# VectorE's order in the expert stage: two low halves ahead of both evictions

## The chip, the cores and the metric

One NeuronCore of a Trainium2 chip runs the whole program. The metric is the device time of one execution in microseconds (us); the time given is the median of several runs, and one execution was taken by the hardware profiler.

## The reference

A decoder layer on 32 sequences of 128 tokens with 256 features: block attention, a gated cross attention, and a layer of experts. Only the last bears on the change:

```python
logits = hidden_states @ router_w + router_b
probs = jax.nn.softmax(logits, axis=-1)
topw, topi = jax.lax.top_k(probs, 4)
topw = topw / jnp.sum(topw, axis=-1, keepdims=True)
...
def body(acc, expert):
    w1e, b1e, w2e, b2e, ce = expert
    hmid = jax.nn.gelu(x @ w1e + b1e, approximate=False)
    return (acc + (hmid @ w2e + b2e) * ce[:, None], None)
```

There are 16 experts with an inner layer of 512, and each of the 4096 tokens goes to 4 of them. The kernel computes only those: each token's normalised row is written four times to a table in memory, sorted by expert, with its weights and its token number beside it.

## The kernel before

Each engine has its own instruction stream, written out by hand; counting semaphores join them. The attention stage takes the first 158 us, the cross attention with routing goes to about 470 us, and the expert stage follows.

The expert stage runs over tiles of 256 rows of one expert (two blocks of 128). How many tiles an expert has comes from the routing at run time, so each engine has a loop over experts (`expert`), a first tile, and a loop over further tiles (`tile`). Products are in fp32r, split in a high and a low part, three products for each: hi x hi, hi x lo, lo x hi (`products`, L1231).

For tile i the engines do this:

- SyncE loads the next rows (`xt_rows`, L520) and their metadata (`xt_meta`: weights and token numbers, L523), the second only after VectorE has copied the earlier metadata out.
- TensorE (`tile`, `ups`, `downs`, `turn`): the up products of tile i for inner quarters 0 and 1; the down products of tile i-1, block 0, with quarters 0 and 1; the up product 2; the transposes of the rows of tile i+1 (L1418); the down products with quarters 2 and 3; the up product 3; and the down products of block 1 of tile i-1. The down products of a block begin with a bias matmul (L1440), which waits for `h_lo[0]` (low half 0 of the same tile) in block 0, and in both blocks for `y_out`, the eviction of the same block of the tile before, which empties the bank. Quarters 2 and 3 wait for `h_lo[2]` and `h_lo[3]`.
- ScalarE: the gelu of each quarter (`hidden`, L1166), the high part of the next rows (`rows`, L1159), and then the four high halves of the inner layer (`high_half`, L1173, which signals `gelu[m]`).
- VectorE (`tile`): the low part of the next rows (`rows`, e_xl, L936); for the inner layer of tile i four low halves (`low_half`, e_hl, L942), each e_h minus its high half; the evictions of the two blocks of tile i-1 (`evict`): a copy of the row numbers (e_idx, L949) and the product of the result by its weights (e_y, L950); and the copies of the metadata (`meta`, L927 and L929). In the first tile of experts 1 to 13 it ends with `split_w`, the low parts of the weights of the expert after next (L765).
- GpSimd (`add`): for each block a short `tick` (L612) and an indirect DMA (L613) that adds the rows of e_y to the output. In the first tile of an expert it waits first until all earlier adds have landed, since the same token can occur in two experts.

An eviction waits for two things: for its products (`summed[k]`), and for the landing of the add that still reads e_y[k] and e_idx[k], that of the same block one tile earlier:

```python
def evict(i, e, k):
    dve.wait_ge(summed[k].sem, summed[k].at(i))
    dve.wait_ge(added[k].sem, added[k].at(i))
```

The order of VectorE's tile is the order in which the code is written; nothing reorders it.

Of the kernel before, what the change touches and what calls it, by code (L numbers as in the profile page):

```python
# [102 lines left out]
def has(t):  # L103

    return not (isinstance(t, int) and t < 0)
# [36 lines left out]
def decoder_layer(nc, x, ctx_t, w_qk_t, w_v_t, w_o_t, gate_w_t, gate_b, gn_w, gn_b,  # L142
                  router_w, router_b, w1, b1, w2, b2, consts, row_ids, out):
    stack = ExitStack()
    with stack:
# [492 lines left out]
        def _(dve):  # L638
# [117 lines left out]
            def split_w(e, u, quarter):  # L756

                at = slice(quarter * WN // 4, (quarter + 1) * WN // 4)
                dve.wait_ge(w_hi_s.sem, w_hi_s.at(e, quarter + 1))
                if quarter == 0:  # L760
                    dve.tensor_copy(b2_r[u][0:1, :], b2_in[:, u % 2])
                if quarter == 1:
                    dve.wait_ge(w_lo_s.sem, w_lo_s.at(e, 1))
                    dve.tensor_tensor(b2_r[u][32:33, :], b2_in[:, u % 2], b2_r[u][0:1, :].bitcast(F32), ALU.subtract)
                dve.tensor_tensor(w_lo[u][:, at], w_in[:, u % 2, at], w_hi[u][:, at].bitcast(F32), ALU.subtract  # L765
                                  ).then_inc(w_lo_s.sem, 1)
# [155 lines left out]
            def meta(i):  # L922

                dve.wait_ge(ld_meta.sem, ld_meta.at(i))
                if has(i - 2):
                    dve.wait_ge(y_out.sem, y_out.at(i))
                dve.tensor_copy(e_wt[:, bass.ds(i % 2, 1)].rearrange("p a k e -> p (a k) e"),  # L927
                                xt_meta[:, :, 0:EXPERTS])
                dve.tensor_copy(e_id[:, bass.ds(i % 2, 1)].rearrange("p a k -> p (a k)"),  # L929
                                xt_meta[:, :, EXPERTS].bitcast(U32)).then_inc(rows_meta.sem, 1)  # L930

            def rows(i):

                dve.wait_ge(rows_hi.sem, rows_hi.at(i))
                now = bass.ds(i % 2, 1)
                dve.tensor_tensor(e_xl[:, now].rearrange("p a c r -> p (a c) r"), ps_x,  # L936
                                  e_xh[:, now].rearrange("p a c r -> p (a c) r").bitcast(F32), ALU.subtract).then_inc(rows_lo.sem, 1)

            def low_half(i, m):

                dve.wait_ge(gelu[m].sem, gelu[m].at(i))
                dve.tensor_tensor(e_hl[:, m], e_h[:, m], e_hh[:, m].bitcast(F32), ALU.subtract  # L942
                                  ).then_inc(h_lo[m].sem, 1)
# [5 lines that stand above are left out]
                dve.tensor_copy(e_idx[k][:], e_id[:, bass.ds(i % 2, 1), k])  # L949
                dve.tensor_scalar(e_y[k][:], ps_y[k], e_wt[:, bass.ds(i % 2, 1), k, bass.ds(e, 1)].rearrange(  # L950
                    "p a b -> p (a b)"), None, ALU.mult).then_inc(y_out.sem, 1)

            def tile(i, e, e_before, split=None):

                rows(i + 1)
                if has(i - 1):
                    evict(i - 1, e_before, 0)
                low_half(i, 0)
                low_half(i, 1)
                if has(i - 1):  # L960
                    evict(i - 1, e_before, 1)
                meta(i + 1)
                low_half(i, 2)
                low_half(i, 3)
                if split:
                    for quarter in range(4):
                        split_w(*split, quarter)

            def expert(e, u, first, end, splits):

                splits = splits and not (isinstance(e, int) and e == 0)
                tile(first, e, e - 1, (e + 2, (u + 2) % 4) if splits else None)
                with dve.If(end > first + 1):
                    with dve.Fori(first + 1, end) as i:
                        tile(i, e, e)
# [541 lines left out]
```

## Time and profile before

| what | us |
|---|---|
| median of 3 runs | 991.93 (991.79 to 992.97) |
| the profiled execution | 993.94 |
| its span in the profile | 992.2 |
| TensorE busy in the span | 909.6 (92%) |
| VectorE busy | 650.2 (66%) |
| ScalarE busy | 598.6 (60%) |
| GpSimd busy | 435.5 (44%) |

The chain of work that ended last goes through TensorE for 64% of the span, and for 8% through the landings of the adds to the output. The page counts 144 of these adds, two for each tile, and 14 loads of an expert's weights by ScalarE's queue. The granted clock of TensorE has a mean of 0.96 of full speed. The engines' busy times overlap, so a share near 100% on TensorE says that the others matter only where they make it wait, or where they come after its last product.

### The profile page before, as it was taken

The numbers are of one execution on the slowest core, as the hardware profiler recorded it, in microseconds if no ns is written. First come the engines' busy times: TensorE is split into PE (matmuls) and PEld (weight loads), VectorE is DVE, ScalarE is ACT, GpSimd is POOL, SyncE is SP. The second block draws the span as 40 slices with busy tenths as digits, with TensorE's granted clock in tenths as the row PEclk, the third lists the DMA queues.
The fourth block names the chain that finished last, engine by engine and source line by source line (L and its number), as shares of the span: only waits on it lengthen the run. The fifth ranks groups of instructions, "written<-read, shape, count | busy, mean of one in ns | idle before, by whom it ended". The sixth has DMA issues, their size and how long they took to land.

```text
span 992.2 us, 26389 instructions
## 1 busy us (share of the span) xinstructions
PE 909.6 (92%) x7049; PEld 854.8 (86%) x7050; DVE 650.2 (66%) x2054; ACT 598.6 (60%) x1724; POOL 435.5 (44%) x593
## 2 busy tenths in 40 slices
PE   9999969999999999982869799979999999799995
PEld 6999958888888889871768799979999989799995
DVE  6777746888888888874255565556565565375553
ACT  4555536777767777762545566557665666475662
POOL 3111100255455455456134355544555555355555
PEclk9999988999999999985788999999999999999998
DMA  6400001243333333324466645665564765645554
GB/s 200 133 0 0 1 24 47 68 146 109 104 112 107 101 109 113 107 88 156 135 150 135 166 75 89 114 116 120 90 142 78 151 129 90 144 73 93 87 88 56
DMA packets 114737, 100.35 MB, mean 101 GB/s; under 512 B 31152, under 2 KB 106048, under 8 KB 114688
## 3 DMA queue, kind: packets, MB, share of 16 engines
q0 software_dynamic: 26976, 38.03, 21.4%
q1 hardware_dynamic: 76484, 47.07, 17.5%
q10 hardware_dynamic: 11228, 14.70, 4.5%
q8 instruction: 19, 0.31, 0.1%
q14 instruction: 30, 0.25, 0.1%
HBM read 52.82 MB, written 46.92 MB: 101 GB/s over the span
## 4 chain that ended last, share of the span: by engine, by line
PE 64%; DVE 9%; DMA 9%; issue 6%; ACT 3%; DVEq 3%; POOL 2%; SPq 1%; ACTq 1%; POOLq 0%
PE psum L1231 36%; DMA out_rows<-e_y,e_idx 8%; PE psum L1376 5%; PE psum L1372 3%; PE psum L1352 3%; PE psum L1418 2%; PE psum L1329 2%; PE psum L1325 2%; DVE w_parts L765 1%; PE psum L1296 1%; PE psum L1358 1%; DVE e_y L950 1%; PE psum L1340 1%; PE psum L1327 1%; PE psum L1241 1%
## 5 line engine op out<-in xcount | busy, mean ns | idle before, releaser
L1231 PE MATMUL psum<-e_xh,w_parts 128*128 (+1 forms) x1152 | 248.8, 289 | 28.1 <-DVE e_xl L936 20.1
L613 POOL DMA_INDIRECT out_rows<-e_y,e_idx x144 | 237.2, 1647 | 59.4 <-issue 56.5
L1231 PEld LDWEIGHTS psum<-e_xh,w_parts 128*128 128x128 f32 x1152 | 197.7, 195 | 31.8 <-issue 31.8
L1231 PE MATMUL psum<-w_parts,e_hh 128*128 128x256 f32 x1152 | 218.9, 285 | 1.3 <-DVE e_hl L942 1.3
L1166 ACT ACTIVATE e_h<-psum,e_b 128x256 f32<-128x256 f32 x288 | 133.1, 475 | 132.5 <-PE psum L1231 116.2
L1231 PEld LDWEIGHTS psum<-w_parts,e_hh 128*128 128x128 f32 x1152 | 177.0, 190 | 2.2 <-DVE e_hl L942 2.1
L1231 PE MATMUL psum<-e_xl,w_parts 128*128 (+1 forms) x576 | 165.1, 287 | 0.0
L1231 PE MATMUL psum<-w_parts,e_hl 128*128 128x256 f32 x576 | 161.0, 279 | 0.0
L600 POOL DMA_INDIRECT routed_rows<-pay,r_dst x128 | 125.4, 980 | 45.5 <-issue 44.6
L936 DVE TENSOR_TENSOR e_xl<-psum,e_xh 128x512 f32 (+1 forms) x73 | 50.4, 691 | 139.8 <-ACT e_xh L1159 139.8
L612 POOL TENSOR_TENSOR tick<-half 1x1 f32 (+1 forms) x144 | 43.3, 300 | 198.9 <-DVE e_y L950 178.7
L942 DVE TENSOR_TENSOR e_hl<-e_h,e_hh 128x256 fp32r<-128x256 f32 x288 | 109.6, 421 | 13.1 <-ACT e_hh L1173 13.0
L1376 PE MATMUL psum<-x_qt,c_x 128*128 128x128 f32 x512 | 115.1, 317 | 0.0
L1231 PEld LDWEIGHTS psum<-e_xl,w_parts 128*128 128x128 f32 x576 | 112.3, 195 | 0.0
L1231 PEld LDWEIGHTS psum<-w_parts,e_hl 128*128 128x128 f32 x576 | 109.0, 189 | 0.0
L1173 ACT CAST e_hh<-e_h 128x256 fp32r<-128x256 f32 x288 | 104.2, 408 | 3.5 <-issue 0.2
L1372 PE MATMUL psum<-v_c,x_c 128*128 128x33 f32 x512 | 82.0, 244 | 0.4 <-DVE x_c L849 0.2
L1372 PEld LDWEIGHTS psum<-v_c,x_c 128*128 128x128 f32 x512 | 77.6, 192 | 1.2 <-DVE x_c L849 0.3
L1376 PEld LDWEIGHTS psum<-x_qt,c_x 128*128 128x128 f32 x512 | 78.4, 195 | 0.0
L950 DVE TENSOR_SCALAR e_y<-psum,e_wt 128x256 f32<-128x256 f32 x144 | 69.1, 480 | 0.8 <-issue 0.4
L1418 PE MATMUL psum<-cst,xt_rows 128*128 128x128 f32 x292 | 44.8, 277 | 15.6 <-DMA xt_rows<-routed_rows 15.6
L1159 ACT CAST e_xh<-psum 128x512 f32 (+1 forms) x73 | 42.9, 587 | 24.9 <-PE psum L1418 20.7
(198 smaller groups left out, 1823.0 us busy)
## 6 DMA issues: line engine op xcount, KB each, us to landing
xt_rows<-routed_rows SPq DMA_DIRECT2D x73, 256.0 KB
w_in<-w ACTq DMA_DIRECT2D x28, 512.0 KB
routed_rows<-pad SPq DMA_DIRECT2D x16, 288.0 KB, 2.9
res<-x SPq DMA_DIRECT2D x16, 256.0 KB, 2.8
c_t<-ctx_t SPq DMA_DIRECT2D x32, 128.0 KB
c_x<-ctx_t SPq DMA_DIRECT2D x128, 32.0 KB
out_rows<-res SPq DMA_DIRECT2D x32, 128.0 KB
xt_meta<-routed_rows SPq DMA_DIRECT2D x73, 32.0 KB
```

What stands on the lines that cost most here:

```text
L600: pool.indirect_dma_start(routed, bass.IndirectOffsetOnAxis(ap=r_dst[:, slot, k:k + 1], axis=0), pay[:, slot, :], None).then_inc(scatter[s ...
L612: pool.tensor_tensor(tick[0:1, bass.ds(BLOCKS * i + k, 1)], half[0:1, 0:1], half[0:1, 0:1], ALU.add)
L613: pool.indirect_dma_start(out, bass.IndirectOffsetOnAxis(ap=e_idx[k][:], axis=0), e_y[k][:], None, compute_op=ALU.add).then_inc(added[k].s ...
L936: dve.tensor_tensor(e_xl[:, now].rearrange("p a c r -> p (a c) r"), ps_x, e_xh[:, now].rearrange("p a c r -> p (a c) r").bitcast(F32), ALU ...
L942: dve.tensor_tensor(e_hl[:, m], e_h[:, m], e_hh[:, m].bitcast(F32), ALU.subtract).then_inc(h_lo[m].sem, 1)
L950: dve.tensor_scalar(e_y[k][:], ps_y[k], e_wt[:, bass.ds(i % 2, 1), k, bass.ds(e, 1)].rearrange("p a b -> p (a b)"), None, ALU.mult).then_i ...
L1166: act.activation(e_h[:, m], ps_hid[m], ACT.Gelu, bias=e_b1[:, m:m + 1]).then_inc(hidden_s[m].sem, 1)
L1173: act.copy(e_hh[:, m], e_h[:, m]).then_inc(gelu[m].sem, 1)
L1231: mm = pe.matmul(out_, a, b, start=(first and n == 0), stop=(last and n == len(todo) - 1))
L1372: mm = pe.matmul(ps_h[u][:, h], x_c[:, h], v_c[:, u, h], start=True, stop=True)
L1376: mm = pe.matmul(ps_s[:, h], c_x[:, v, h // 4, h % 4], x_qt[:, v, h // 4], start=True, stop=True)
L1418: mm = pe.transpose(ps_x[:, c, k * P:(k + 1) * P], xt_rows[:, k, c * P:(c + 1) * P], ident)
```

## The change

In VectorE's tile the eviction of block 0 of the neighbouring tile moves from before the low halves 0 and 1 to behind them, so that both evictions stand together. Nothing else is changed; the lines below move up by one.

```diff
             def tile(i, e, e_before, split=None):

                 rows(i + 1)
-                if has(i - 1):
-                    evict(i - 1, e_before, 0)
                 low_half(i, 0)
                 low_half(i, 1)
                 if has(i - 1):
+                    evict(i - 1, e_before, 0)
                     evict(i - 1, e_before, 1)
                 meta(i + 1)
                 low_half(i, 2)
```

VectorE's instructions in the loop over an expert's further tiles, before. In brackets stand the semaphores for which a row waits: gelu0 is the high half 0, summed0 the products of block 0, added0 the landing of the add of block 0, down3 the last products of block 1.

```order
L936 TENSOR_TENSOR e_xl<-psum,e_xh 128x512
L948 ISA [waits summed0]
L949 ISA [waits added0]
L949 COPY e_idx<-e_id 128x1
L950 ISA
L950 TENSOR_SCALAR e_y<-psum,e_wt 128x256
L942 TENSOR_TENSOR e_hl<-e_h,e_hh 128x256 [waits gelu0]
L942 TENSOR_TENSOR e_hl<-e_h,e_hh 128x256 [waits gelu1]
L949 ISA [waits added1,down3]
L949 COPY e_idx<-e_id 128x1
L950 ISA
L950 TENSOR_SCALAR e_y<-psum,e_wt 128x256
```

The same place in the changed kernel:

```order
L936 TENSOR_TENSOR e_xl<-psum,e_xh 128x512
L942 TENSOR_TENSOR e_hl<-e_h,e_hh 128x256 [waits gelu0]
L942 TENSOR_TENSOR e_hl<-e_h,e_hh 128x256 [waits gelu1]
L948 ISA [waits summed0]
L949 ISA [waits added0]
L949 COPY e_idx<-e_id 128x1
L950 ISA
L950 TENSOR_SCALAR e_y<-psum,e_wt 128x256
L949 ISA [waits added1,down3]
L949 COPY e_idx<-e_id 128x1
L950 ISA
L950 TENSOR_SCALAR e_y<-psum,e_wt 128x256
```

The two low halves with their waits for gelu0 and gelu1 stand ahead of the waits for summed0 and added0; the second eviction follows the first directly.

In the first tile of an expert that splits weights, the rows behind the evictions on VectorE, the same in both kernels:

```order
L927 COPY e_wt<-xt_meta 128x32
L929 ISA
L929 COPY e_id<-xt_meta 128x2
L942 TENSOR_TENSOR e_hl<-e_h,e_hh 128x256 [waits gelu2]
L942 TENSOR_TENSOR e_hl<-e_h,e_hh 128x256 [waits gelu3]
L761 CAST b_r<-b_in 1x256 [waits w_hi_s]
L765 TENSOR_TENSOR w_parts<-w_in,w_parts 128x512
```

Nothing moved here; the metadata copies, the low halves 2 and 3 and the split are behind both evictions before and after.

TensorE, the rows of a tile that wait for VectorE's low halves and evictions, the same in both kernels:

```order
L1439 ISA [waits h_lo0]
L1440 MATMUL psum<-b_r,ones_r 128x256 [waits y_out]
...
L1231 MATMUL psum<-w_parts,e_hh 128x256 [waits h_lo1]
...
L1418 MATMUL psum<-cst,xt_rows 128x128 [waits rows_lo,ld_rows]
...
L1231 MATMUL psum<-w_parts,e_hh 128x256 [waits h_lo2]
...
L1231 MATMUL psum<-w_parts,e_hh 128x256 [waits h_lo3]
```

No row moved on TensorE; its bias matmul waits for the low half 0 and for the eviction of block 0, whichever comes last.

## Rows read from the trace of the kernel before

**Rows 1.** The expert stage's stretch: us; busy (count) of PE, PEld, DVE, ACT, POOL; clock; DMA

```profile
470.00:992.00 522.00, 473.28 (x3892) 466.89 (x3892) 289.73 (x873) 307.52 (x718) 261.12 (x288) 0.96 0.58 111
```

**Rows 2.** Waits of TensorE in the expert stage: us in total, times, longest us

```profile
PE psum L1231 <- DVE e_xl L936: 20.1, 10, 5.4
PE psum L1440 <- DVE e_hl L942: 1.8, 2, 1.3
```

**Rows 3.** Waits of VectorE in the expert stage, same columns

```profile
DVE e_idx L949 <- DMA out_rows<-e_y,e_idx: 54.8, 57, 2.8
```

**Rows 4.** Timeline of VectorE, an undisturbed tile: start, us, engine, line, op, [idle before, releaser]

```profile
602.36 0.14 DVE L949 COPY e_idx<-e_id 128x1 uint32 x1
602.42 0.47 DVE L950 TENSOR_SCALAR e_y<-psum,e_wt 128x256 f32<-128x256 f32 x1
603.17 0.78 DVE L942 TENSOR_TENSOR e_hl<-e_h,e_hh 128x256 fp32r<-128x256 f32 x2 [0.28 <-ACT e_hh L1173]
603.87 0.15 DVE L949 COPY e_idx<-e_id 128x1 uint32 x1
604.61 0.27 DVE L927 COPY e_wt<-xt_meta 128x32 f32 x1
604.82 0.76 DVE L942 TENSOR_TENSOR e_hl<-e_h,e_hh 128x256 fp32r<-128x256 f32 x2
...
610.19 0.15 DVE L949 COPY e_idx<-e_id 128x1 uint32 x1
```

**Rows 5.** Timeline of TensorE, the same tile

```profile
604.97 0.28 PE L1440 MATMUL psum<-b_r,ones_r 128*128 128x256 f32 x1
...
606.83 0.48 PE L1231 MATMUL psum<-w_parts,e_hh 128*128 128x256 f32 x2
```

**Rows 6.** Timeline of GpSimd, the two adds of the same tile

```profile
603.73 1.66 POOL L613 DMA_INDIRECT out_rows<-e_y,e_idx  x1 [0.47 <-issue]
...
605.69 1.56 POOL L613 DMA_INDIRECT out_rows<-e_y,e_idx  x1 [0.24 <-issue]
```

**Rows 7.** Timeline of VectorE: a second eviction after an expert's start; evictions far from one

```profile
752.78 0.15 DVE L949 COPY e_idx<-e_id 128x1 uint32 x1 [1.13 <-DMA out_rows<-e_y,e_idx]
...
913.13 0.14 DVE L949 COPY e_idx<-e_id 128x1 uint32 x1
...
922.07 0.15 DVE L949 COPY e_idx<-e_id 128x1 uint32 x1 [1.02 <-DMA out_rows<-e_y,e_idx]
...
925.77 0.14 DVE L949 COPY e_idx<-e_id 128x1 uint32 x1
...
934.67 0.15 DVE L949 COPY e_idx<-e_id 128x1 uint32 x1 [0.98 <-DMA out_rows<-e_y,e_idx]
```

**Rows 8.** Timeline of GpSimd: the adds of an expert's first tile, and two second adds

```profile
746.24 1.56 POOL L613 DMA_INDIRECT out_rows<-e_y,e_idx  x1 [0.46 <-DVE e_y L950]
...
748.11 1.56 POOL L613 DMA_INDIRECT out_rows<-e_y,e_idx  x1 [0.24 <-issue]
...
917.52 1.72 POOL L613 DMA_INDIRECT out_rows<-e_y,e_idx  x1 [0.46 <-issue]
...
929.63 1.71 POOL L613 DMA_INDIRECT out_rows<-e_y,e_idx  x1 [0.46 <-issue]
```

**Rows 9.** Timeline of SyncE's DMA queue: the load of a row tile

```profile
930.75 0.37 SPq L520 DMA_DIRECT2D xt_rows<-routed_rows  x1
```

**Rows 10.** Timeline of TensorE: a bias matmul that waited

```profile
559.78 0.38 PE L1440 MATMUL psum<-b_r,ones_r 128*128 128x256 f32 x1 [1.32 <-DVE e_hl L942]
```

**Rows 11.** Timeline of ScalarE: the high halves in an expert of one tile

```profile
508.34 1.34 ACT L1173 CAST e_hh<-e_h 128x256 fp32r<-128x256 f32 x4
```

**Rows 12.** Timeline of GpSimd: the adds before the last two

```profile
977.72 1.66 POOL L613 DMA_INDIRECT out_rows<-e_y,e_idx  x1 [0.48 <-issue]
...
979.80 1.72 POOL L613 DMA_INDIRECT out_rows<-e_y,e_idx  x1 [0.36 <-issue]
```

**Rows 13.** Timeline of VectorE: the last eviction

```profile
983.90 0.15 DVE L949 COPY e_idx<-e_id 128x1 uint32 x1 [1.51 <-DMA out_rows<-e_y,e_idx]
```

## The prediction

> **What bounds the kernel now.** I began with the stretches by stage: the expert stage is the last 522 us of the 992.2 us span, and TensorE is busy in 473 of them [rows 1]. Then the waits: the reader is to see how little of TensorE's idle time belongs to the low halves. It waits 20.1 us for the row tiles' low part e_xl, and 1.8 us, two times, at the bias matmul of the down products (L1440) for e_hl [rows 2]. VectorE in turn waits 54.8 us, 57 times, for the landing of an earlier add before it copies the indices (L949) [rows 3]. So the question is what the moved instructions do to those landings.
>
> Next, one undisturbed tile on the timeline. I count from the start of its first index copy, 602.36 [rows 4]. The first eviction runs at 0 to 0.53. The low halves 0 and 1 start at 0.81: VectorE stood idle 0.28 us before, since ScalarE's high half 0 was not there. The second eviction's index copy starts at 1.51, the metadata copy at 2.25, the low halves 2 and 3 at 2.46. TensorE's bias matmul, which needs low half 0 and also the first eviction, runs at 2.61, and the products with low half 2 start at 4.47 [rows 5]. GpSimd starts the two adds at 1.37 and 3.33 [rows 6], and the tile's period is 6.32 us: 913.13 to 925.77 is two tiles [rows 7]. The page's 144 evictions are 72 tiles, and 72 x 6.32 is 455 us: the undisturbed tile is TensorE's own time.
>
> **Plain tiles.** Low halves 0 and 1 can't start before 0.81, where they start now, because ScalarE sets that. They end at 1.6, and both evictions come behind them: the first at about 1.5 (now 0), its product done at 2.1; the second, with nothing between, at about 2.1 (now 1.5). The moved instructions are the same in number and length, so VectorE's sum does not change. Everything that they feed moves:
> - The bias matmul has the first eviction at 2.1 and wants it at 2.61 [rows 5]: 0.5 us of slack where 2.1 us were. Cost nothing, with 0.5 us for cover.
> - The first add starts at 1.5 + 1.37 = 2.9. GpSimd generates the adds one behind the other, 1.96 us apart in this tile [rows 6] and 1.87 us apart in 746.24 to 748.11 [rows 8]. So the second add starts at 2.9 + 1.9 = 4.8 instead of 3.3: 1.5 us later, although its own eviction is only 0.6 us later. That is the price of having both evictions together.
> - The next tile's second eviction waits for that landing. Where the second add started at 3.33, it had landed before 7.83 (610.19 in the trace, no wait). In other tiles of the same length the second add starts at 3.86 to 4.39 (929.63 and 917.52 [rows 8]), and the eviction that waits for it comes at 8.90 and 8.94 (934.67 and 922.07 [rows 7]): the landing stays at one place while the start moves by half a microsecond. Between them SyncE issues the next row tile, at 4.98 (930.75 [rows 9]); I read it so that the add's packets get behind that load and land with its end. A start at 4.8 should then land at 8.9 to 9.3, the eviction at 2.6 to 3.0 of its tile.
> - Low half 2 is done 1.35 us after the second index copy (0.95 to its start [rows 4], 0.4 for itself), so at 3.95 to 4.35, and TensorE wants it at 4.47 [rows 5]. The second eviction may come at 3.05 (4.47 less 1.35 and some 0.07 for the signal). Cost 0 for the likely landing; nothing of the slack is left at its late end.
> - Bound above: if an add that starts at 4.8 takes 4.8 us, the eviction is at 9.6, that is 3.28 of a 6.32 us tile and 0.2 us past the slack, so each tile is 0.2 us longer. (4.8 is the mean of the two times from a second add's start to its eviction in rows 7 and 8, 4.55 and 5.04.) About 46 tiles (72 less two at each of 13 experts whose first tile also splits weights) make 9.2 us. Bound below: 0, as TensorE does not wait there now. I take 0, by the landings that stay in place, and keep 9.2 for the range.
>
> The metadata load on SyncE follows the metadata copy and is issued up to 1.6 us later, still ahead of the row load at 5.0, and is wanted a tile later: nothing.
>
> **A gain.** Where the first eviction waits for its add, the low halves no longer wait with it. But the bias matmul needs both. Now it is released by low half 0, about 0.93 us after the index copy starts (0.53 and 0.4); afterwards by the first eviction, 0.6 us after the same start. So each such stall gives 0.3 us back, not its length: 1.32 us at 559.78 [rows 10] is mostly the landing, and stays. The two waits of rows 2, and two more places for shorter ones: -1.2 us.
>
> **Starts of experts.** In an expert's first tile GpSimd holds its adds until all earlier ones have landed. Take 746.24 [rows 8]: it starts when the second add of the tile before is in. After the change that add starts some 0.3 us later, the pair follows it, and the second eviction of the next tile, at 752.78 now after a wait of 1.13 us [rows 7], comes 0.35 us later; low half 2 of that tile already is at TensorE's limit. Per expert between 0 (the landing is held by the 1 MB weight load that starts there) and 0.75 us (the pair of low halves, all of it, ahead of the evictions in the tiles in which the splits follow). I take 0.35 us for 13 experts: 4.5 us.
>
> **Experts of one tile.** There the chain runs through VectorE's own sequence. ScalarE's high halves begin at 508.34 [rows 11], so the first is there at 508.7, while VectorE is done with e_xl at 508.5: an idle quarter of a microsecond that an eviction fills now. 0.3 us at three places: 0.9 us.
>
> **The end.** Nothing hides this. In the tile before the last the first add starts at 977.72 and the second at 979.80 [rows 12], and the last eviction waits for it until 983.90 [rows 13]. With the low halves ahead, the first starts 1.6 us later, the second 1.5 us later, and the landing, the last eviction and the last add follow: +1.5 us.
>
> **Sum.** 0 - 1.2 + 4.5 + 0.9 + 1.5 = +5.7 us. The profiled execution took 993.94 us, its span 992.2; it becomes 999.6. The median of the runs is 991.93, 2.0 less than the profiled execution: 991.93 + 5.7 = 997.6 us.
>
> **A rule against it.** A first add's generation lies beside the metadata copies and low halves 2 and 3, a second add's beside nothing: 1.66 and 1.56 us [rows 6]. 0.1 us for the whole overlap. The Trainium skill, "SBUF — State Buffer", section "SBUF: two separate sides", says that such a copy locks GpSimd out of the port pair that they share, so that it cannot write the descriptors of its DMAs until the copy ends. By that rule the first add's generation would be longer by those instructions, and by the row it is not.
>
> **The rivals.**
> - *The second add becomes the bound in plain tiles.* For it: 4.55 and 5.04 us from start to eviction, and a start as late as 4.8 has no row. Against it: landings at a constant 8.9. Decides where the second eviction comes later than 3.05 in its tile. 997.6 + 9.2 = 1006.8.
> - *Landings at the expert starts are held by the weight loads, not by the adds.* Then 4.5 us fall away, and 991.93 - 1.2 + 0.9 + 1.5 = 993.1, no change that counts.
> - *Faster.* At a start of an expert the first eviction waits, then come the low halves (0.75 us), then the second eviction waits only 0.2 to 0.3 us more. If the landings don't move, the low halves lie inside the first wait, the second eviction, low halves 2 and 3 and the split come up to 0.3 us sooner, and that split is what TensorE waits for (e_xl, 20.1 us). 13 x 0.3 = 3.9; 991.93 - 3.9 - 1.2 + 1.5 = 988.3. Against it: the adds are later by rows 6, so landings that don't move need another cause.
> - *GpSimd stands still while VectorE copies.* If generation stopped for the metadata copies and the low halves, some 1.0 us [rows 4], the second add would start at 5.8, land 4.1 us later at the soonest (979.80 to 983.90), and the eviction be at 9.9, 0.5 past the slack: 46 x 0.5 is 23, 1020 us. The rule above would bring this; rows 6 price it at 0.1.
> - That the change doesn't do what it says I rule out: VectorE's sequence is as written. That the low halves come no earlier in a plain tile is part of the forecast.
>
> **Chances.** Forecast 0.54, bound in plain tiles 0.16, no change 0.17, faster 0.10, standstill 0.03. The forecast's own range is 994 to 1001. From 990.5 to 1006.8 the range takes in the forecast, the no-change case and the first rival, 0.87; a part of each lies outside. A measurement of this kernel tells about 0.2%, 2 us, from no change. Slower by more: the forecast but for a little, both slow rivals, 0.71. Within: 0.19. Faster: 0.10.
>
> **What would show it.** In a plain tile: low halves 0 and 1 directly after e_xl with the same short idle time; the second add 1.9 us after the first, starting 4.8 us after where the first index copy was; the second eviction still 2.5 to 3.1 into the old tile, the period 6.3 us. Wrong if the period of plain tiles is 6.4 us or more (first rival), if TensorE's wait for e_hl grows to more than 5 us, if the period after an expert's start does not grow, or if the last eviction is not 1.5 us later against the last products.

## The result and the profile after

| kernel | median us | runs |
|---|---|---|
| before | 992.45 | 991.79 to 994.47, 4 runs |
| changed | 1007.05 | 1005.58 to 1009.76, 4 runs |
| changed, on another occasion | 1002.54 | 1000.25 to 1004.74, 4 runs |
| before, beside that | 992.12 | 989.92 to 996.49, 17 runs |

The change makes the kernel slower: the ratio to before is 1.0144 (95% interval 1.0124 to 1.0163) the first time and 1.0103 (1.0072 to 1.0134) the second. The forecast of 997.6 us had the sign; its range, 990.5 to 1006.8 us, ended 0.25 us below the first median.

The profiled execution of the changed kernel took 1005.58 us, 11.6 us more than that of before. Its page:

```profile
span 1003.8 us, 26389 instructions
PE 915.1 (91%) x7049; PEld 855.6 (85%) x7050; DVE 656.5 (65%) x2054; ACT 596.4 (59%) x1724; POOL 424.4 (42%) x593
```

The waits of TensorE in the expert stage (total us, times, longest us) answer to rows 2:

```profile
PE psum L1230 <- DVE e_xl L936: 23.4, 13, 5.4
PE psum L1230 <- DVE e_hl L942: 4.0, 10, 0.8
PE psum L1439 <- DVE e_y L950: 1.3, 3, 0.8
```

Their sum was 23.2 us (with 1.3 us for the low halves at the products, L1231, which rows 2 leave out) and is 28.7, some 5 us more and less than the stage grew. TensorE's weight loads (PEld) have rows of their own, and there the low halves stand out; in before this one was 2.1 us, 4 times:

```profile
PEld psum L1230 <- DVE e_hl L942: 10.2, 24, 1.0
```

The same view of VectorE (rows 3) and of ScalarE:

```profile
DVE e_idx L949 <- DMA out_rows<-e_y,e_idx: 60.5, 62, 2.9
DVE e_hl L942 <- ACT e_hh L1172: 45.2, 64, 0.8
```

```profile
ACT e_h L1165 <- DVE e_hl L942: 52.5, 38, 2.4
```

In before, the wait of VectorE for ScalarE's high halves was 13.0 us, 46 times, and the last of these was 13.1 us, 13 times: ScalarE's gelu of an inner quarter waits until VectorE has taken the low half of the same quarter of the tile before. Now it waits 38 times.

One plain tile, on VectorE's timeline, to be laid beside rows 4:

```profile
609.98 0.69 DVE L936 TENSOR_TENSOR e_xl<-psum,e_xh 128x512 f32 x1 [0.94 <-ACT e_xh L1158]
611.44 0.78 DVE L942 TENSOR_TENSOR e_hl<-e_h,e_hh 128x256 fp32r<-128x256 f32 x2 [0.77 <-ACT e_hh L1172]
612.14 0.15 DVE L949 COPY e_idx<-e_id 128x1 uint32 x1
613.59 0.15 DVE L949 COPY e_idx<-e_id 128x1 uint32 x1 [0.81 <-DMA out_rows<-e_y,e_idx]
...
614.56 0.75 DVE L942 TENSOR_TENSOR e_hl<-e_h,e_hh 128x256 fp32r<-128x256 f32 x2
616.33 0.69 DVE L936 TENSOR_TENSOR e_xl<-psum,e_xh 128x512 f32 x1 [1.02 <-ACT e_xh L1158]
```

The first index copy of before stood 0.61 us behind the start of e_xl. I count from that place, 610.59 here, as the prediction does. The low halves 0 and 1 start at 0.85, where they started before (0.81); they are no earlier, and their wait for ScalarE, 0.28 us, is 0.77 us now because the eviction no longer fills it. The first eviction comes at 1.55, the second at 3.0, after a wait. GpSimd's adds of the tile before:

```profile
606.88 1.56 POOL L613 DMA_INDIRECT out_rows<-e_y,e_idx  x1 [0.47 <-issue]
...
608.77 1.70 POOL L613 DMA_INDIRECT out_rows<-e_y,e_idx  x1 [0.25 <-issue]
```

That tile's place is 603.86, so the second add starts at 4.9, and the eviction that waits for it follows 4.82 us later (613.59). TensorE, in the same tile and in the next:

```profile
608.01 0.60 PE L1417 MATMUL psum<-cst,xt_rows 128*128 128x128 f32 x4
608.75 0.50 PE L1230 MATMUL psum<-w_parts,e_hh 128*128 128x256 f32 x2
...
614.75 0.60 PE L1417 MATMUL psum<-cst,xt_rows 128*128 128x128 f32 x4
615.10 0.48 PE L1230 MATMUL psum<-w_parts,e_hh 128*128 128x256 f32 x2
```

The products with low half 2 follow the transposes after 0.74 us in one tile and after 0.35 us in the next; in before it was 0.35 us (606.48 to 606.83). The difference, 0.39 us, is the stall. The matmuls' rows in the view of waits don't count it, since the transposes' modelled end lies inside it; the weight load ahead of the product does:

```profile
608.75 0.30 PEld L1230 LDWEIGHTS psum<-w_parts,e_hh 128*128 128x128 f32 x2 [0.38 <-DVE e_hl L942]
```

A tile with the stall lasts 6.73 us (603.25 to 609.98), the next 6.35: the tile that was stretched gives the add that much more time. The second eviction was at 3.45 in the first of them (607.31) and at 3.00 in the next. So it goes tile by tile: what the second eviction is past 3.05, the end of the slack in the prediction, the tile is longer than 6.32 us, to within 0.1 us in nearly all of the 43 tiles counted below. These excesses add up to 7.8 us in the changed kernel (3.8 in its execution on the other occasion) and to 1.0 in before.

The other way to read it is a table of the starts of e_xl, at both ends of the stretches in which an expert has only further tiles:

| stretch (tiles) | before, us per tile | changed | changed, again |
|---|---|---|---|
| 10 | 6.32 | 6.46 | 6.45 |
| 8 | 6.30 | 6.63 | 6.43 |
| 6 | 6.34 | 6.52 | 6.45 |
| 5 | 6.36 | 6.47 | 6.40 |
| 14 | 6.39 | 6.52 | 6.43 |
| all 43, total over before | | +7.6 us | +3.9 us |
| the other tiles of the stage | | +4.4 | +3.3 |
| from the last e_xl to the last eviction | | +1.3 | +1.3 |

Plain tiles carry 7.6 of 13.2 us of the stage in the first profiled execution and 3.9 of 8.5 in the second. (In both the stage began 1.5 us earlier than in before, so 11.6 are left of the first.) The share that differs between the two occasions is mostly that of the plain tiles: the stall depends on when each add lands. Each column is one execution. That of before took 993.94 us, 1.5 more than its median, and the tiles around the starts of experts differ by some 3 us between two executions of one kernel (see -1.6 and -4.7 below), so the second row from the end is the least certain.

### The profile page after: what moved, and what is told of

Same layout as the page of the kernel before. It is cut to its first block, busy times and chain, and to the rows that moved or that the text cites. A ratio compares the mean times of both kernels' runs of the same rounds, so it can differ in the third digit from the quotient of the medians.

```text
span 1003.8 us, 26389 instructions
## 1 busy us (share of the span) xinstructions
PE 915.1 (91%) x7049; PEld 855.6 (85%) x7050; DVE 656.5 (65%) x2054; ACT 596.4 (59%) x1724; POOL 424.4 (42%) x593
## 4 chain that ended last, share of the span: by engine, by line
PE 52%; DMA 13%; DVE 11%; issue 9%; POOL 5%; ACT 4%; DVEq 3%; SPq 1%; POOLq 1%; ACTq 1%
PE psum L1230 25%; DMA out_rows<-e_y,e_idx 12%; PE psum L1375 5%; PE psum L1351 3%; PE psum L1371 3%; DVE e_y L950 2%; PE psum L1328 2%; PE psum L1324 2%; POOL out_rows L613 2%; DVE e_hl L942 2%; DVE w_parts L765 2%; POOL routed_rows L600 2%; PE psum L1295 1%; PE psum L1417 1%; PE psum L1357 1%
## 5 line engine op out<-in xcount | busy, mean ns | idle before, releaser
L613 POOL DMA_INDIRECT out_rows<-e_y,e_idx x144 | 230.7, 1602 | 53.1 <-issue 43.4
L1230 PEld LDWEIGHTS psum<-w_parts,e_hh 128*128 128x128 f32 x1152 | 177.3, 190 | 10.7 <-DVE e_hl L942 10.2
L612 POOL TENSOR_TENSOR tick<-half 1x1 f32 (+1 forms) x144 | 53.7, 373 | 229.5 <-DVE e_y L950 214.0
L949 DVE COPY e_idx<-e_id 128x1 uint32 x144 | 21.6, 150 | 60.7 <-DMA out_rows<-e_y,e_idx 60.5
```

Of the source, the lines that this page charges most:

```text
L612: pool.tensor_tensor(tick[0:1, bass.ds(BLOCKS * i + k, 1)], half[0:1, 0:1], half[0:1, 0:1], ALU.add)
L613: pool.indirect_dma_start(out, bass.IndirectOffsetOnAxis(ap=e_idx[k][:], axis=0), e_y[k][:], None, compute_op=ALU.add).then_inc(added[k].s ...
L1230: mm = pe.matmul(out_, a, b, start=(first and n == 0), stop=(last and n == len(todo) - 1))
```

## The experiments

**Is it the wait that stands ahead of low halves 2 and 3?** The changed kernel with the second eviction and the metadata copies behind them:

```diff
                 if has(i - 1):
                     evict(i - 1, e_before, 0)
-                    evict(i - 1, e_before, 1)
-                meta(i + 1)
                 low_half(i, 2)
                 low_half(i, 3)
+                if has(i - 1):
+                    evict(i - 1, e_before, 1)
+                meta(i + 1)
```

> The new order with one more move: low halves 0 and 1, first eviction, low halves 2 and 3, second eviction, metadata copies. My theory now: in the changed kernel the second add starts 4.9 us after the old place of the first index copy and takes 4.8 us to the waiting eviction; low halves 2 and 3 are queued behind that wait, come 0.4 us too late for TensorE in every second plain tile, and plain tiles cost 7.6 us of the 11.6 us between the two profiled executions. It expects that this kernel takes those back: plain tiles at 6.3 us, time 996 to 1000 us, TensorE never held at the product with low half 2, the second eviction still waiting. The rival, that the cost of a plain tile comes from the traffic of the two adds beside the row load or from the later metadata load, expects plain tiles at 6.5 us as in the changed kernel and 1005 to 1008 us, since the adds still start one behind the other and late.

998.29 us, 1.0057 of before (1.0039 to 1.0076). Plain tiles lie +0.6 us in total over before instead of +7.6, while the rest of the stage still costs 5.7 us and the end 1.2. The adds start as late as in the changed kernel (5.0 on the mean of the 43 plain tiles, as there) and the eviction follows after as long (4.7 us). Added up over the tiles, the second eviction is 7.5 us past 3.05, nearly as much as in the changed kernel, and costs 0.6. So late adds by themselves cost a plain tile next to nothing; what is queued behind them does. The rival falls, for plain tiles. The starts of experts keep their cost, and this run does not say why.

**The same move on the old order.** The first eviction stays ahead of the low halves, the second goes with the metadata behind all four.

```diff
                 rows(i + 1)
                 if has(i - 1):
                     evict(i - 1, e_before, 0)
                 low_half(i, 0)
                 low_half(i, 1)
-                if has(i - 1):
-                    evict(i - 1, e_before, 1)
-                meta(i + 1)
                 low_half(i, 2)
                 low_half(i, 3)
+                if has(i - 1):
+                    evict(i - 1, e_before, 1)
+                meta(i + 1)
```

> The order of before with only the second eviction and the metadata copies moved behind low halves 2 and 3; the first eviction stays ahead of the low halves. If what a low half waits behind is the whole matter, this kernel takes the second add's landing (54.8 us of waits, 57 times, in before) out of the way of the low halves and adds no delay to the first add: plain tiles 6.3 us, 1 to 3 us gained at the starts of experts, 989 to 992 us. The rival, that landings set the starts of experts whatever stands ahead of them, expects 992 to 993 us, no change, since the weight split is still behind both evictions.

990.91 us, 0.9981 (0.9966 to 0.9997). It was run again:

> The same kernel as in the run old_lows_before_second (order of before, second eviction and metadata behind all low halves), again, since its gain of 0.2% was at the edge of what can be told: 0.996 to 1.000 of before expected if the gain is real.

990.52 us, 0.9975 (0.9961 to 0.9989). The gain is small and there both times. This version beats both kernels. In its two profiled executions (992.08 and 987.74 us) plain tiles are as long as before (+0.3 and +0.1 us in all) and the others 1.6 and 4.7 us shorter: what there is of a gain lies around the starts of experts, as expected, though single executions do not give its size. ScalarE's wait for the low halves (13.1 us in before) fell; in the first of the two:

```profile
ACT e_h L1166 <- DVE e_hl L942: 3.3, 3, 1.4
```

**Which tiles pay?** The new order only in an expert's further tiles (calls in the loop get `ahead=True`), and only in its first tile:

```diff
-            def tile(i, e, e_before, split=None):
+            def tile(i, e, e_before, split=None, ahead=False):
                 rows(i + 1)
-                if has(i - 1):
+                if has(i - 1) and not ahead:
                     evict(i - 1, e_before, 0)
                 low_half(i, 0)
                 low_half(i, 1)
                 if has(i - 1):
+                    if ahead:
+                        evict(i - 1, e_before, 0)
                     evict(i - 1, e_before, 1)
```

> The new order only in an expert's further tiles, the old one in the first tile of each expert. If plain tiles carry the larger part, this costs 8 to 11 us over before (7.6 in plain tiles, 1.1 at the end, the rest where a first tile follows a further one), 1000 to 1003 us. The rival, that starts of experts carry it, expects at most 4 us, up to 996 us.

> The new order only in the first tile of each expert, the old one in the further tiles. If plain tiles carry the larger part, this costs 1 to 4 us over before, 993 to 996 us; the rival, that starts of experts carry it, expects 7 to 11 us, 999 to 1003 us. If both kernels of this pair together cost much less than the whole change (14.6 us), a late add needs both tiles in the new order.

1.0090 of before (1.0057 to 1.0123) with the further tiles, 1.0034 (1.0015 to 1.0052) with the first tiles. Together 1.24%, between the two measurements of the whole change, so the parts add up within what can be told. In the profiled executions the first has +4.9 us in plain tiles, none in the others and +1.2 at the end; the second -0.7, +3.8 and -0.1. Both kinds of tile pay, the further ones more.

In an expert of one tile the cost can be read off. In before, e_xl at 507.80 to the end of the last weight split at 514.45 took 6.65 us. In the changed kernel the same sequence, the timeline of VectorE:

```profile
506.85 0.69 DVE L936 TENSOR_TENSOR e_xl<-psum,e_xh 128x512 f32 x1 [3.96 <-ACT e_xh L1158]
507.84 0.76 DVE L942 TENSOR_TENSOR e_hl<-e_h,e_hh 128x256 fp32r<-128x256 f32 x2 [0.30 <-ACT e_hh L1172]
...
512.18 1.90 DVE L765 TENSOR_TENSOR w_parts<-w_in,w_parts 128x512 fp32r<-128x512 f32 x3
```

It ends at 514.08, after 7.23 us: 0.58 more. 0.30 of them are the wait for ScalarE's high half (rows 11); the rest is in small differences, among them low halves 2 and 3 (0.82 us for 0.75) and the cast of the biases (0.44 for 0.33). In an expert's first tile with an add in flight the second eviction waits besides (0.34 us at 677.55). How the whole cost around the starts of experts is made up was not taken further apart.

**The lateness of the second add alone.** VectorE's order is that of before; GpSimd does five short operations ahead of each second add.

```diff
                     pool.tensor_tensor(tick[0:1, bass.ds(BLOCKS * i + k, 1)], half[0:1, 0:1], half[0:1, 0:1], ALU.add)
+                    if k == 1:
+                        for c in range(5):
+                            pool.tensor_tensor(pause[0:1, bass.ds(5 * i + c, 1)], half[0:1, 0:1], half[0:1, 0:1],
+                                               ALU.add)
```

> VectorE's order is that of before; GpSimd alone is changed: five more ticks ahead of each second add, which put its start some 1 to 1.5 us later than 3.3 us after the first index copy. It takes the lateness of the second add by itself, with no moved eviction or low half. My theory (a second add this late runs beside the row load and takes 4.8 us to its eviction; low halves 2 and 3 stand behind that eviction) expects plain tiles at 6.4 to 6.6 us and 997 to 1006 us. A rival, that the order on VectorE costs by itself (short evictions in a row, low halves ahead), expects plain tiles at 6.32 us and 991 to 995 us.

1013.04 us, 1.0199 (1.0168 to 1.0230), more than I had expected. Plain tiles +8.5 us in all (6.57 us each in the stretch of 10), the others +9.0, the end +1.6. The rival, that VectorE's order costs by itself, expected 991 to 995 us: with no instruction of VectorE moved, a late second add is enough to bring the plain tiles' cost. (That the order adds nothing of its own there follows from `lows_before_second`, with 0.6 us, and not from this run.) Its timelines, VectorE and GpSimd:

```profile
954.37 0.14 DVE L954 COPY e_idx<-e_id 128x1 uint32 x1
...
960.67 0.14 DVE L954 COPY e_idx<-e_id 128x1 uint32 x1
...
963.82 0.15 DVE L954 COPY e_idx<-e_id 128x1 uint32 x1 [1.54 <-DMA out_rows<-e_y,e_idx]
```

```profile
958.17 1.26 POOL L616 TENSOR_TENSOR pause<-half 1x1 f32 x5
959.59 1.56 POOL L618 DMA_INDIRECT out_rows<-e_y,e_idx  x1 [0.16 <-issue]
```

The add starts at 5.22 of its tile and the eviction comes 4.23 us later, at 9.45. That contradicts the 4.8 us of my own expectation: over the 43 plain tiles the add starts at 5.6 on the mean and the eviction comes 4.15 us later; in the changed kernel it starts at 5.0 and the eviction comes 4.7 us later.

When the row load is issued tells these apart. In this tile SyncE issues it at 959.41, 0.18 us ahead of the add; in the tile of the changed kernel shown above at 609.61, 0.84 us behind it:

```profile
959.41 0.37 SPq L521 DMA_DIRECT2D xt_rows<-routed_rows  x1
```

```profile
609.61 0.37 SPq L520 DMA_DIRECT2D xt_rows<-routed_rows  x1
```

| row load issued, against the add's start | kernel | adds | to the eviction, us |
|---|---|---|---|
| ahead of it, or up to 0.06 us behind | late second add | 34 | 4.0 |
| 0.06 to 0.85 us behind | changed | 32 | 4.7 |
| 0.85 to 1.4 us behind | before | 18 | 4.9 |
| 0.85 to 1.4 us behind | late second add | 4 | 5.2 |

These are the second adds of plain tiles whose eviction waited for them. The table sorts what ran and changes nothing by itself; the next two kernels change the load.

**What makes the landing take 4.7 us?** Only the first 128 of the 256 rows of a tile are loaded, in the new order and in the old. Half of the rows' load is left out and nothing else.

```diff
-                sp.dma_start(xt_rows[:], from_[:, :, 0:DIM]).then_inc(ld_rows.sem, 16)
+                sp.dma_start(xt_rows[:, 0:1], from_[:, 0:1, 0:DIM]).then_inc(ld_rows.sem, 16)
```

> The changed kernel with only the first 128 rows of each row tile loaded (the rest of the row buffer stays as it was, so half of the rows are left out of the load; all products run as before). If the row load in flight is what makes a late second add take 4.8 us instead of about 4.1 (the figure where no row load was in flight, the last two tiles), the time from a second add's start to its eviction falls to 4.2 to 4.5 us, plain tiles go to 6.35 us or less, and the time falls by 5 to 9 us against the changed kernel. If the add takes 4.8 us by itself, plain tiles stay at 6.5 us.

> The kernel before with the same half load of rows. Plain tiles stay at 6.32 us, since TensorE sets them. If the row load delays the landings, the second eviction's waits for the add (54.8 us, 57 times) fall to less than half; if not they stay.

One execution each: 996.04 and 988.50 us, beside 992.44 for before. In the new order with half the load, VectorE and GpSimd:

```profile
959.71 0.15 DVE L949 COPY e_idx<-e_id 128x1 uint32 x1
...
960.69 0.15 DVE L949 COPY e_idx<-e_id 128x1 uint32 x1 [0.40 <-DMA out_rows<-e_y,e_idx]
```

```profile
956.68 1.56 POOL L613 DMA_INDIRECT out_rows<-e_y,e_idx  x1 [0.24 <-issue]
```

From the add's start to the eviction: 4.01 us here, 4.16 on the mean of the 43 plain tiles, against 4.7 with the whole load. The plain tiles' cost over before falls from 7.6 (3.9 the second time) to 1.3 us, or to 2.4 us over the old order with the same half load; the stretch of 10 tiles is at 6.34 us each. ScalarE's waits for the low halves go from 52.5 to 11.2 us. In the old order VectorE waits 26.9 us, 34 times, for the adds, instead of 54.8: 49%, just under the half that I had set. So the row load that is issued shortly behind a late add delays its landing by 0.5 to 0.7 us, and in most plain tiles that is the difference between a stall and none. The expert starts keep their cost (old against new order, half load: 4.4 us), as they should: the row load does not set them.

**A version that went wrong.** The faster order, with two quarters of the weight split ahead of the second eviction in an expert's first tile.

```diff
                 low_half(i, 2)
                 low_half(i, 3)
+                if split:
+                    for quarter in range(2):
+                        split_w(*split, quarter)
                 if has(i - 1):
                     evict(i - 1, e_before, 1)
                 meta(i + 1)
                 if split:
-                    for quarter in range(4):
+                    for quarter in range(2, 4):
                         split_w(*split, quarter)
```

> The faster order (first eviction, low halves 0 to 3, second eviction, metadata) with, in the first tile of an expert, two quarters of the weight split also ahead of the second eviction. If the wait for the second add's landing at the starts of experts still holds up the split, 2 to 4 us less than before, 988 to 991 us, and TensorE's wait for e_xl falls from 15.1 us. The rival, that the later second eviction delays the metadata and GpSimd's next adds by as much as the split gains, expects 991 to 994 us.

1008.94 us, 1.0172 (1.0149 to 1.0195). My expectation was wrong in its sign. The late second eviction makes the second add late, GpSimd holds the next tile's adds until it has landed, and the first eviction of the tile after waits in its turn, with the low halves behind it. VectorE's timeline:

```profile
691.43 0.69 DVE L936 TENSOR_TENSOR e_xl<-psum,e_xh 128x512 f32 x1 [0.73 <-ACT e_xh L1162]
694.72 0.15 DVE L949 COPY e_idx<-e_id 128x1 uint32 x1 [2.61 <-DMA out_rows<-e_y,e_idx]
694.93 0.48 DVE L950 TENSOR_SCALAR e_y<-psum,e_wt 128x256 f32<-128x256 f32 x1
695.33 1.42 DVE L942 TENSOR_TENSOR e_hl<-e_h,e_hh 128x256 fp32r<-128x256 f32 x4
```

Here the rival had named the mechanism, though not its size.

The changed kernel was run once more beside the last two kernels (the last two rows of the first table):

> The changed kernel on the same chip as the two others, for comparison: 1.012 to 1.017 of before, plain tiles near 6.5 us.

The ratio, 1.0103, lies under the 1.012 that I expected.

A second buffer for the evicted rows and their numbers, which would take the evictions' wait away, was not tried: the adds of two tiles would be in flight on one semaphore, and the choice of a semaphore by a tile's parity would need branches. How much a plain tile would gain by it is open.

## Why the prediction was wrong

- **The moves and their times: right.** Low halves no earlier in a plain tile (0.85 for 0.81), first eviction at 1.55 (forecast 1.5), adds 1.9 us apart, second add at 4.9 (forecast 4.8). The slack, up to 3.05 for the second eviction, is what the periods of the tiles show. Of the signs, the "same short idle time" ahead of the low halves was wrong (0.77 us for 0.28), since no eviction fills it.
- **The step that failed: "Cost 0 for the likely landing".** I read from rows 7 and 8 that an add which starts between 3.9 and 4.4 lands at one place, 8.9, because the row load holds it there, and carried that on to a start at 4.8. Two tiles carried it. The eviction came at 9.7 after the add of 608.77 (4.9 of its tile), and at 9.7 on the mean of the 43 plain tiles. That is 2.7 to 3.6 of its own tile in most of them, for a slack that ends at 3.05. Measured in place of 0: 7.6 us, and 3.9 us on the second occasion. The half load shows that the row load is what lengthens the landing; that part of the reading was right. What was not there is the fixed end: it is there for adds that start 0.7 to 1.1 us ahead of the load (evictions at 8.7 to 9.05 in nine tiles in a row of the stretch of 14 in before, for starts of 3.86 to 4.39), and the forecast used it for an add that starts 0.2 us ahead of the load.
- **The trace of before had such starts.** The rival's text says that a start as late as 4.8 "has no row". Before has four in a row at the head of the stretch of 14 tiles: 5.7, 6.2, 5.0 and 5.1 of their tiles. The second of them (the tile's place is 893.22) and its eviction:

```profile
899.43 1.56 POOL L613 DMA_INDIRECT out_rows<-e_y,e_idx  x1 [0.24 <-issue]
```

```profile
903.49 0.15 DVE L949 COPY e_idx<-e_id 128x1 uint32 x1 [0.46 <-DMA out_rows<-e_y,e_idx]
```

  The evictions come at 9.9, 10.3, 9.6 and 9.3, all behind 8.9, and the two tiles in which the first two of them lie last 6.85 and 6.71 us. These rows would have moved the weight to the first rival.
- **A second term put at nothing: the metadata load "still ahead of the row load at 5.0".** SyncE issues the two from one queue, and in the tile shown the metadata load, held by the late eviction, goes out at 4.7 (608.57) and the row load 1.04 us behind it, at 5.75. In the middle one of the 43 tiles the row load is at 5.4, where it was at 5.0. It can be a part of the cost and not the whole: six tiles of the changed kernel with their row load before 5.2 have the eviction at 9.45 on the mean, 27 with a later one at 9.66, and the slack ends at 9.37 (6.32 and 3.05).
- **The first rival was this case**, at 1006.8 us and a chance of 0.16. Its condition (a second eviction past 3.05) and its arithmetic (4.8 us from the start) are what the trace shows. It put 0.2 us on each of 46 tiles; measured are 0.18 and 0.09 on each of 43. It comes as 0.2 to 0.4 in every second tile, which I had not seen: a stretched tile gives the next add time. The end of the range was this rival's time with 0.23 rounded to 0.2; unrounded, 46 tiles give 10.6 us and 1008.2, so that the first median lies outside by less than that rounding.
- **The stall's second way in.** I had weighed low half 2 only against TensorE's products. ScalarE's gelu of quarter 2 also waits for it, since both use the same e_h, and it wants it about 0.15 us sooner (606.68 in the undisturbed tile of before, 606.83 for TensorE). The tiles grow only from 3.05 on, though, so it is TensorE's wait that sets their length. The waits of ScalarE and of the weight loads are where the changed kernel shows the stall. The sign "TensorE's wait for e_hl grows to more than 5 us" came by the weight loads (10.2 us) and not by the matmuls (4.0).
- **The bias matmul: right.** No stall in plain tiles with 0.5 us of slack; three waits of 1.3 us in all elsewhere.
- **A gain of 1.2 us: not seen apart.** TensorE no longer waits for e_hl at the bias matmul, but for e_y: 0.33 us at 560.26 where it was 1.32 (rows 10).
- **Starts of experts and experts of one tile:** forecast 4.5 + 0.9 - 1.2 = 4.2 us, measured 4.4 and 3.3, though partly by other means: an expert of one tile costs 0.58 us, not 0.3, and the gain of 1.2 was not seen. That the sums lie so close is in part luck.
- **The end:** forecast +1.5, measured +1.3 from the last e_xl to the last eviction.
- **The standstill of GpSimd: out.** The first add (606.88) lies beside the metadata copies and its generation takes 1.56 us, as that of an add with nothing beside it did in before [rows 6]. The second (608.77) has low halves 2 and 3 beside its start and takes 1.70 us, 0.14 us more; the sum would have needed 1.0. The Trainium skill ("SBUF — State Buffer", section "SBUF: two separate sides") says that a VectorE operation in a two-port mode, which a copy in fp32 from SBUF to SBUF brings about, keeps GpSimd from writing descriptors until it ends. Of the instructions here that is said of such copies and not of the subtractions of the low halves, which the prediction counted in. By that rule the first add's generation would grow by the metadata copies, up to some 0.35 us; the trace does not agree, as it stays at 1.56 us with the copies inside it. What grows, by 0.1 to 0.16 us, lies beside subtractions.

The error is one of size in one term, and of where I put the weight: the bound of that term stood in the text, by two measured times, and the value taken was its lower end by a pattern of two rows. With 7.6 in place of 0 the sum is 13.3 us; the medians differ by 14.6 the first time and 10.4 the second.

## What to carry to other kernels

When work is moved on an in-order engine, look not only at what comes sooner but at the transfer that the delayed step starts, and at everything queued behind the next wait for it; here the low halves that were put ahead gained nothing, and the two left behind the later landing lost. Put a step that waits for a landing behind all work that another engine is waiting for: that move of the second eviction took the new order from 1.4% (1.0% the second time) over before to 0.6%, and the old order to 0.2% below it. An observed landing time is good for starts inside the observed interval only; beyond it, the forecast should take the slower bound when the slack is of the same size as the spread.

## What the runs showed of the hardware

- An add of 128 rows of 1 KB issued by GpSimd takes about 4.0 to 4.1 us from its start to the waiting eviction when no row load is in flight (979.80 to 983.90), when the load is issued at or before the add's start, and on most tiles with half a load. It takes 4.7 us on the mean when a load of 256 KB is issued 0.06 to 0.85 us behind its start, and 4.9 to 5.2 us at 0.85 to 1.4 us.
- Two such adds one behind the other start 1.87 to 1.96 us apart at the least. With both evictions behind the low halves the second add therefore starts 1.5 us later than in an undisturbed tile of before, as the first does.
- Metadata copies of 0.18 and 0.17 us on VectorE inside an add's generation leave it at 1.56 us; beside the subtractions of two low halves (0.75 us) it takes 1.6 to 1.7 us.
- The delay feeds itself. In the order of before, some stretches have the second eviction at 1.5 of each tile without a wait and others at 2.5, with one, for a dozen tiles in a row, at the same period of 6.32 us. With half of the row load the last stretch has none of those waits from its sixth tile on.
